# Expert gate and up products as three fp32r products, and attention's product with V on 32-column tiles

**Profile.** One profiled execution on the slowest core, in us unless ns is written; L12 is line 12 of the kernel. 1 busy time (PEld: TensorE's weight loads), 2 busy tenths in 40 slices (PEclk: granted clock), 3 DMA queues, 4 the chain that ended last, 5 costly groups with the idle time before them and its releaser, 6 DMA issues. The chain is left out here.

```text
span 3261.7 us, 35900 instructions
## 1 busy us (share of the span) xinstructions
PE 2459.0 (75%) x10577; PEld 1636.0 (50%) x10577; DVE 1893.5 (58%) x2430; ACT 992.4 (30%) x1600; POOL 979.7 (30%) x582
## 2 busy tenths in 40 slices
PE   7999466666666667672995968999997697099991
PEld 3444222222222222451562757898896576088881
DVE  5777599999999999654003426676674411211113
ACT  4455233333332332301111115555553211023220
POOL 2111366666666666103002003000000111333335
PEclk9999799899998998885997988999998799599996
DMA  3443666674766756346004459533433411567776
GB/s 138 153 153 144 228 220 197 198 230 151 230 204 178 222 179 222 128 161 255 10 19 152 168 184 293 120 66 67 103 87 111 169 66 39 195 208 245 237 240 226
DMA packets 252369, 537.85 MB, mean 165 GB/s; under 512 B 20564, under 2 KB 83300, under 8 KB 251588
## 3 DMA queue, kind: packets, MB, share of 16 engines
q1 hardware_dynamic: 240084, 494.68, 47.3%
q0 software_dynamic: 12144, 41.43, 3.3%
HBM read 376.46 MB, written 159.57 MB: 164 GB/s over the span
## 5 line engine op out<-in xcount | busy, mean ns | idle before, releaser
L596 POOL TENSOR_TENSOR scan_inp<-scan_du,scan_b_bc 128x1024 f32<-128x1024 f32 x256 | 600.7, 2351 | 374.3 <-DVE scan_h L611 319.6
L611 DVE TENSOR_TENSOR_SCAN scan_h<-scan_decay,scan_inp 128x1024 f32<-128x1024 f32 x256 | 582.1, 2279 | 36.2 <-POOL scan_inp L596 35.9
L673 PE MATMUL scan_ps_y<-scan_hc,scan_ident 128*128 128x512 f32 x1024 | 514.2, 626 | 76.2 <-DVE scan_y L623 76.2
L582 ACT ACTIVATE scan_decay<-scan_delta,scan_a_cur 128x1024 f32<-128x1024 f32 x256 | 286.2, 1118 | 640.0 <-DVE scan_h L611 640.0
L655 PE MATMUL scan_ps_c<-scan_cs,scan_sel 96*128 96x512 bf16 x512 | 161.0, 397 | 268.7 <-DVE scan_hc L635 236.1
L635 DVE TENSOR_TENSOR scan_hc<-scan_h,scan_ps_c 128x1024 f32<-128x1024 f32 x256 | 306.1, 1196 | 46.9 <-PE scan_ps_c L655 46.9
L673 PEld LDWEIGHTS scan_ps_y<-scan_hc,scan_ident 128*128 128x128 f32 x1024 | 203.8, 201 | 256.9 <-issue 137.6
L1399 PE MATMUL att_ps_o<-att_pT,att_v 128*128 128x128 f32 x2304 | 304.1, 278 | 0.0
L1399 PEld LDWEIGHTS att_ps_o<-att_pT,att_v 128*128 128x128 f32 x2304 | 281.7, 194 | 1.3 <-issue 0.6
L655 PEld LDWEIGHTS scan_ps_c<-scan_cs,scan_sel 96*128 96x128 bf16 x512 | 34.4, 100 | 477.4 <-DVE scan_hc L635 421.0
L1434 ACT ACTIVATE att_p<-att_sm,att_low 128x128 f32<-128x128 f32 (+7 forms) x256 | 198.9, 777 | 182.8 <-DVE att_low L1471 138.0
(11 more groups left out here) (277 smaller groups left out, 3999.0 us busy)
## 6 DMA issues: line engine op xcount, KB each, us to landing
scan_b_bc<-s_b SPq DMA_DIRECT2D x256, 512.0 KB, 10.6
att_q<-s_q SPq DMA_DIRECT2D x32, 512.0 KB, 13.1
att_kT<-s_k SPq DMA_DIRECT2D x32, 512.0 KB, 14.8
s_xs<-att_zeros POOLq DMA_DIRECT2D x31, 512.0 KB, 11.9
moe_xs<-s_xs SPq DMA_DIRECT2D x31, 512.0 KB, 3.9
moe_wg<-in_wg SPq DMA_DIRECT2D x31, 512.0 KB, 4.0
moe_wu<-in_wu SPq DMA_DIRECT2D x31, 512.0 KB, 4.9
moe_wd<-in_wd SPq DMA_DIRECT2D x31, 512.0 KB, 5.6
```

Source lines behind the costliest of these rows:

```text
L582: nc.scalar.activation(decay[:, n % RD, :], delta[:, b, :], ACT.Exp, scale=a_cur[:, b, n:n + 1]).then_inc(exp_ok, 1)
L596: nc.gpsimd.tensor_tensor(inp[:, n % R, :], du[:, b, :], b_bc[:, k, :], ALU.mult).then_inc(inp_ok, 1)
L611: nc.vector.tensor_tensor_scan(h[:, n % NH_, :], decay[:, n % RD, :], inp[:, n % R, :], 0.0, ALU.mult, ALU.add).then_inc(scan_ok, 1)
L673: last = nc.tensor.matmul(ps_y[:, half * 512:half * 512 + 512], ident[:, :], hc[:, n % R, half * 512:half * 512 + 512], start=(n == 0), st ...
```

**Old kernel.**

- Time, median of 3 runs: 3269.29 us (3262.08 to 3269.7)
- The profiled execution: own time, span: 3263.42 us, 3261.7 us
- Its granted TensorE clock, mean: 0.903 of full speed
- TensorE matmuls, busy: 2459.0 us (75%)
- VectorE, busy: 1893.5 us (58%)
- ScalarE, busy: 992.4 us (30%)
- GpSimd, busy: 979.7 us (30%)

**Reference program.**

```python
# attention: 16 heads of 32, causal
att = jnp.einsum('bhqd,bhkd->bhqk', q, k) / math.sqrt(HEAD_DIM)
att = jnp.where(causal[None, None, :, :], jnp.float32(-1000000000.0), att)
att = jax.nn.softmax(att, axis=-1)
out = jnp.einsum('bhqk,bhkd->bhqd', att, v)
# routed experts: 16, two for each token, hidden width 256
def _swiglu(x, wg, wu, wd):
    return jax.nn.silu(x @ wg) * (x @ wu) @ wd
for e in range(E):
    routed = routed + mask[..., e:e + 1] * _swiglu(x, wg[e], wu[e], wd[e])
```

**Patch.** In attention `v` with its memset and copies goes. The product reads the 32 columns of a head in `v_rows` and writes 32 partitions of the result; the four heads of a query tile are multiplied together, once the transposed weights of all four are in `pT`, which now holds eight units. In the experts wg and wu are split into an fp32r part (ScalarE) and a rest (VectorE), as is the turned input, and gate and up products go through `exact_product`, as the down product does. SyncE's loads wait for the splits. `exact_product`:

The diff, first attention:

```diff
@@ -1258,6 +1258,7 @@
     U = B * UB
     LATE = NQT // 2 * UQ
     NORM = 4
+    NPT = 2 * HG
     SCALE = 1.0 / float(HD) ** 0.5
     HIGH = 3.0e38
     Z_ROWS = 2 * P
@@ -1267,11 +1268,10 @@
         q = s.sb("q", [P, B, HG, L])
         kT = s.sb("kT", [P, B, HG, L])
         v_rows = s.sb("v_rows", [P, B, NQT, P])
-        v = s.sb("v", [P, B, NQT, HG, P])
         sm = s.sb("sm", [P, R, L])
         low = s.sb("low", [P, R])
         p = s.sb("p", [P, R, L])
-        pT = s.sb("pT", [P, 2, NQT, P])
+        pT = s.sb("pT", [P, NPT, NQT, P])
         total = s.sb("total", [P, NORM, HG])
         oT = s.sb("oT", [P, 2, P])
...
@@ -1333,26 +1333,10 @@
 
         @block.gpsimd
         def _(pool):
-            nc.gpsimd.memset(v[:, :, :, :, :], 0.0).then_inc(v_zero, 1)
             nc.gpsimd.memset(zeros[:, :, :], 0.0).then_inc(z_ok, 1)
-            pool.wait_ge(v_zero, Z + 1)
-
-            def place(group, b):
-
-                s.hold(pool, g_in[b], Z + (group + 1) * G_LOADS * 16)
-                for h in range(HG):
-                    c = slice(h * HD, (h + 1) * HD)
-                    nc.gpsimd.tensor_copy(v[:, b, :, h, c], v_rows[:, b, :, c]).then_inc(v_ok, 1)
-
-            for b in range(B):
-                place(0, b)
-
             pool.wait_ge(z_ok, Z + 1)
             with pool.Fori(0, N_TILES * SLOT_TILE // Z_ROWS) as i:
                 nc.gpsimd.dma_start(rows(a["s_xs"], i * Z_ROWS, Z_ROWS), zeros[:, :, :]).then_inc(z_out, 16)
-            with pool.Fori(1, NHG) as i:
-                for b in range(B):
-                    place(i, b)
             pool.wait_ge(z_out, N_TILES * SLOT_TILE // Z_ROWS * 16)
 
         @block.tensor
...
@@ -1378,26 +1362,25 @@
                     pe.wait_ge(exp_ok, Z + i * U + u + R + 1)
                     for half in range(t // 4 + 1):
                         if half == 0:
-                            pe.wait_ge(e0_ok, Z + i * U + u)
+                            pe.wait_ge(e0_ok, Z + i * U + u + R)
                         else:
                             pe.wait_ge(e1_ok, Z + late(i, u))
                         for k in range(4 * half, min(4 * half + 4, t + 1)):
                             last = nc.tensor.transpose(ps_t[:, half, k % 4, :], p[:, u % R, k * P:(k + 1) * P], ident[:, :])
                         last.then_inc((t0_full, t1_full)[half], 1)
 
-                def weigh(u):
-                    b, t, h = unit(u)
-                    if h == 0:
-
-                        pe.wait_ge(norm_ok, Z + (i * B + b) * NQT + t + NORM - 1)
-                        if t == 0:
-                            pe.wait_ge(v_ok, Z + (i * B + b + 1) * HG)
-                    pe.wait_ge(e0_ok, Z + i * U + u + 1)
+                def weigh(n):
+                    b, t = n // NQT, n % NQT
+
+                    pe.wait_ge(norm_ok, Z + i * B * NQT + n + NORM - 1)
+                    pe.wait_ge(e0_ok, Z + i * U + (n + 1) * UQ + R)
                     if t >= 4:
-                        pe.wait_ge(e1_ok, Z + late(i, u) + 1)
+                        pe.wait_ge(e1_ok, Z + late(i, n * UQ) + UQ)
                     for k in range(t + 1):
-                        last = nc.tensor.matmul(ps_o[:, t % 2, 0:P], v[:, b, k, h, :], pT[:, u % 2, k, :],
-                                                start=(h == 0 and k == 0), stop=(h == HG - 1 and k == t))
+                        for h in range(HG):
+                            c = slice(h * HD, (h + 1) * HD)
+                            last = nc.tensor.matmul(ps_o[c, t % 2, 0:P], v_rows[:, b, k, c], pT[:, (n * UQ + h) % NPT, k, :],
+                                                    start=(k == 0), stop=(k == t))
                     last.then_inc(pv_ok, 1)
 
                 def turn_back(n):
...
@@ -1410,11 +1393,11 @@
                     if u + AHEAD + 1 < U:
                         score(u + AHEAD + 1)
                     turn(u)
-                    if u:
-                        weigh(u - 1)
-                    if u >= UQ and u % UQ == 2:
+                    if u >= UQ and u % UQ == 0:
+                        weigh(u // UQ - 1)
+                    if u >= UQ and u % UQ == 3:
                         turn_back(u // UQ - 1)
-                weigh(U - 1)
+                weigh(U // UQ - 1)
                 turn_back(U // UQ - 1)
 
         @block.scalar
...
 
                 def read_out(n):
 
-                    act.wait_ge(pv_ok, Z + i * U + (n + 1) * UQ + R)
+                    act.wait_ge(pv_ok, Z + i * B * NQT + n + 1 + 2)
                     nc.scalar.copy(oT[:, n % 2, :], ps_o[:, n % 2, 0:P]).then_inc(oT_ok, 1)
 
                 for u in range(AHEAD):
@@ -1448,9 +1431,9 @@
                     if t >= 4:
 
                         act.wait_ge(t1_full, Z + late(i, u) + 1)
-                        act.wait_ge(pv_ok, Z + i * U + u + R - 1)
-                        nc.scalar.copy(pT[:, u % 2, 4:t + 1, :], ps_t[:, 1, 0:t - 3, :]).then_inc(e1_ok, 1)
-                    if u >= UQ and u % UQ == 1:
+                        act.wait_ge(pv_ok, Z + i * B * NQT + u // UQ + 1)
+                        nc.scalar.copy(pT[:, u % NPT, 4:t + 1, :], ps_t[:, 1, 0:t - 3, :]).then_inc(e1_ok, 1)
+                    if u >= UQ and u % UQ == 2:
                         read_out(u // UQ - 1)
                 read_out(U // UQ - 1)
...
-            nc.vector.nop().then_inc(pv_ok, R)
+            nc.vector.nop().then_inc(pv_ok, 2)
+            nc.vector.nop().then_inc(e0_ok, R)
...
@@ -1495,8 +1479,8 @@
                     n = min(t + 1, 4)
 
                     dve.wait_ge(t0_full, Z + i * U + u + 1)
-                    dve.wait_ge(pv_ok, Z + i * U + u + R - 1)
-                    nc.vector.tensor_copy(pT[:, u % 2, 0:n, :], ps_t[:, 0, 0:n, :]).then_inc(e0_ok, 1)
+                    dve.wait_ge(pv_ok, Z + i * B * NQT + u // UQ + 1)
```

Then the experts (the order of the first loads and the last tiles is left out):

```diff
         ident = s.sb("ident", [P, P])
-        wg = s.sb("wg", [P, W, KD, I_E])
-        wu = s.sb("wu", [P, W, KD, I_E])
+        wgu = s.sb("wgu", [P, W, 2, KD, I_E])
+        wgu_hi = s.sb("wgu_hi", [P, W, 2, KD, I_E])
+        wgu_lo = s.sb("wgu_lo", [P, W, 2, KD, I_E])
         wd = s.sb("wd", [P, W, KI, D])
         xs = s.sb("xs", [P, W, ST, D])
-        xT = s.sb("xT", [P, W, KD, SLOT_TILE])
+        xT_hi = s.sb("xT_hi", [P, W, KD, SLOT_TILE])
+        xT_lo = s.sb("xT_lo", [P, W, KD, SLOT_TILE])
...
+            def after_turn(j, w):
+
+                if not fixed(j) or j + W < N_TILES:
+                    s.hold(sp, t_full, Z + (j + 1) * 2)
+                    load_x(j + W, w)
+
+            def after_gu_split(j, w):
+                if not fixed(j) or j + W < N_TILES:
+                    s.hold(sp, w_lo_ok, Z + (j + 1) * 2)
+                    load_gu(j + W, w)
+
+            def after_d_split(j, w):
+                if not fixed(j) or j + W < N_TILES:
+                    s.hold(sp, wd_lo_ok, Z + j + 1)
+                    load_d(j + W, w)
 
             def store(j, w):
                 s.hold(sp, y_read, Z + (j + 1) * ST + ST)
                 sp.dma_start(rows(a["s_ys"], j * SLOT_TILE, SLOT_TILE), y[:, w, :, :]).then_inc(y_out[w], 16)
...
+            def step(j, w):
+                after_gu_split(j + 2, w)
+                after_turn(j + 2, w)
+                after_d_split(j + 1, 1 - w)
+                store(j, w)
...
-            def gates_and_ups(j, w, n):
+            def gates_and_ups(j, w):
                 pe.wait_ge(t_read, Z + (j + 1) * 2 + 2)
-                pe.wait_ge(w_in[w], Z + (n + 1) * 32)
 
                 pe.wait_ge(h_ok, Z + j + 1)
-                for ps, wt, done in ((ps_g, wg, g_full), (ps_u, wu, u_full)):
+                xT = [(xT_hi[:, w, k, :], xT_lo[:, w, k, :]) for k in range(KD)]
+                for g, (ps, done) in enumerate(((ps_g, g_full), (ps_u, u_full))):
+                    pe.wait_ge(w_lo_ok, Z + j * 2 + g + 1)
                     for m in range(KI):
-                        for k in range(KD):
-                            last = nc.tensor.matmul(ps[:, w, m * SLOT_TILE:(m + 1) * SLOT_TILE], wt[:, w, k, m * P:(m + 1) * P],
-                                                    xT[:, w, k, :], start=(k == 0), stop=(k == KD - 1))
+                        c = slice(m * P, (m + 1) * P)
+                        last = exact_product(nc, ps[:, w, m * SLOT_TILE:(m + 1) * SLOT_TILE],
+                                             [(wgu_hi[:, w, g, k, c], wgu_lo[:, w, g, k, c]) for k in range(KD)], xT)
                     last.then_inc(done, 1)
...
+            def split_gu(j, w, n):
+
+                act.wait_ge(w_in[w], Z + (n + 1) * 32)
+                if not fixed(j) or j >= W:
+                    act.wait_ge(u_full, Z + j - 1)
+                for g in range(2):
+                    nc.scalar.copy(wgu_hi[:, w, g, :, :].bitcast(F32R), wgu[:, w, g, :, :]).then_inc(w_hi_ok, 1)
+
+            def turned(j, w):
+
+                if not fixed(j) or j >= W:
+                    act.wait_ge(u_full, Z + j - 1)
+                for kk in range(2):
```

(145 more changed lines are left out.)

**Predicted.** The prediction took TensorE to bound both attention and the routed experts. It summed 3269 - 34 (experts) - 75 (attention) = 3160 us, with a range of 3085 to 3260 us.

**Outcome.** The kernel now needs 3.4% less time.

The changed kernel takes 3154.38 us (median of 4 runs, 3152.64 to 3160.15) against 3265.75 us for the kernel before (median of 4), measured beside it: a ratio of 0.966, 95% interval 0.9642 to 0.9677. Its profiled execution took 3155.07 us, with a span of 3153.3 us and a mean granted clock of 0.895.

The account below looks back on a forecast made before the run.

Parts of the forecast that it names:

- two of its terms: Whole kernel: 34 us less among the routed experts and 75 us less in attention.
- TensorE bounds both stages: Kernel before: TensorE busy 418 of 438 us in attention and 332 of 351 us among the routed experts.
- the two gains add: Whole kernel: 34 us from the experts and 75 us from attention both come off 3269 us.
- the 48 fp32r products of a tile: Experts: three fp32r products at 0.125 us replace 0.45 us; 6.0 us a tile for 7.2, 37 us less over 31 tiles.
- The splits: Experts: ScalarE's added work is 3.1 us a tile and VectorE's 2.0 us, both staying under TensorE's 10 us.
- Those of the first tile: Experts: the first tile's splits cost about 3 us.
- the experts' whole term: Routed experts: 37 us less from products, about 3 us for the first tile's splits, net 34 us less.
- two column tiles to overlap: Attention's product with V: a head's two records share a tile, so an overlap of two rather than four.
- an overlap of two: Attention: the product's about 280 us halved, TensorE falling to some 360 us; the stage 75 us less, 508 to 433.
- a full overlap of four: Attention: with four tiles overlapping, VectorE would bound the stage at about 400 us.
- The way to the other side: Attention: tiles do not overlap, bursts starve VectorE, some 60 us more, kernel about 3295 us; chance of slower 0.16.
- attention's term: Attention: 75 us less, from 508 to 433 us.

**Why the time was forecast well and two of its terms were not.**

The main cause of the gain is the overlap of attention's products with V on different 32-column tiles. The kernel went from 3265.75 to 3154.38 us, and 60 of these 111 us are attention's: with the change made in attention alone the kernel took 3207.93 us against 3268.29. The same matmuls in an order that keeps to one column tile for a whole head took 3272.65 us, so the order of these matmuls is worth about 118 us: without it attention loses what the experts gain. A further record of this product costs 0.109 us with one tile in turn, 0.054 with two and 0.027 with four, while each lasts about 0.28 us in all three.

- The prediction said that TensorE bounds both stages and that the two gains add. That the gains add held: attention was 69.1 us shorter and began 12.7 us late, the experts were 52.1 us shorter, and the spans differ by 108.4 us. That TensorE bounds them held for the kernel before; in the changed attention it was busy 375 of 443 us, and in the middle query tiles VectorE set the pace.
- It said that the 48 fp32r products of a tile save 1.2 us and so 37 us in all. Between undisturbed tiles the period fell from 10.54 to 9.38 us, which is 36 us over 31 tiles. A product came every 0.12 us where 0.125 was estimated, so 5.8 us a tile in place of 6.0; the f32 products took 6.9 us and not 7.2, as a group of sixteen records is followed by the next after 3.45 us and not after the 3.6 to the end of its last record. The two errors are alike and nearly cancel. The splits stayed hidden behind the other tiles' products, as forecast: ScalarE was busy 190 and VectorE 129 of the stage's 303 us. Those of the first tile cost 3.0 us, as the prediction had it.
- It made the experts' whole term 34 us, and it was 52.1. The step that failed is that TensorE's waits among the experts were not counted. The kernel before asked for the gate and up weights only once the down weights had been split, and TensorE then waited for them at the head of a tile. With the new attention in place and f32 products among the experts, early gate and up loads took the kernel from 3207.93 to 3197.84 us and the experts' stage from 353.0 to 343.9 us. The changed kernel's order of loads does this in passing. Against the kernel with early loads and f32 products it also spares 1.6 us of waits that were left between tiles, and 7.2 us at the last tile: there the last down product waits 0.21 in place of 5.85 us for GpSimd, as ScalarE takes up the last gate before it reads out the down product, and it runs at the higher clock.
- It expected two column tiles to overlap, because the two records of one f32 product share a tile. This step failed: four overlapped, two records of a product or not. The Trainium skill, "TensorEngine Tiling (Array Packing)", section "Tiling Modes", Key Properties, says that different tiles can run weight loads and matmuls in parallel; the trace agrees, with 0.109, 0.054 and 0.027 us a record.
- It took 75 us off attention for an overlap of two, from 508 us (512.3 between the first score and the last result) to 433. This size failed as well, the other way: two tiles in turn gave 481.5 us, 31 less than before, and four gave 443.2 us where the prediction had about 400 for a full overlap. The stage was sized by the busy totals of its engines. VectorE's total is 349 us, but it still waits at the small query tiles, where every step is short and hangs on the one before, at the start of each group, and behind each burst. Only in the middle query tiles is it busy 93% of the time. The Trainium skill, "TensorEngine Tiling (Array Packing)", section "PSUM Bottleneck", says that once tiling has made TensorE faster, copies out of PSUM may become the bottleneck; the trace agrees here, as VectorE's mask pass and its copy of the transposed weights, both read from PSUM, are most of what fills those 93%. In the 20 us around the start of the second group (2085 to 2105 us) it is busy 8.85. TensorE's clock was left out of the sum as well. It was at the lower of its two levels (0.50 of full speed, 1.2 GHz) at the start of each of the four groups, after a gap between groups in which TensorE had little work (busy 1.41 us from 2085 to 2090 us), for some 65 us in all where the kernel before had some 35; both are estimates from granted clocks in stretches of 4 us. How much of the missing time is the clock's and how much the short dependent steps' was not separated.
- It did not see that the removal of GpSimd's memset and copies also removed a wait. The zeroing of the routed rows had stood behind the first loads of V, and without that it began at 1943.7 us in place of 1990.1 and competed with attention's first loads, so that TensorE's wait for them grew from 34.7 to 45.4 us. That is 10.7 of the 12.7 us by which the first score came later; the other 2.0 lie in code ahead of attention that is the same in both kernels. With the zeroing held until these loads had landed, and nothing else changed, this wait was 34.5 us and the kernel took 3145.19 us, 9 to 11 us less.
- The way to the other side that it named, no overlap and bursts that starve VectorE, is real. With one tile in turn attention took 562.7 us, 50 more than before, near the 60 forecast. It did not happen because the change loops over the heads innermost.

So 3160 us came out near 3154.38 because errors cancelled: attention's term was 19 us too large (75 against the 56.4 us that reached the end) and that of the experts 18 us too small (34 against 52.1).

**What to carry to other kernels.**

Products that use only 32 columns of the array can run four at a time, but only if matmuls next to each other in the program are on different column tiles: put the tile in the innermost loop. Size a stage's new length from where its other engines wait, stretch by stage, and not from their busy totals. When work is deleted, look for what had waited for it: here a store that had been late by accident came early and cost 9 to 11 us. And when a product gets faster, see whether its operands already came just in time.

**What the runs showed of the hardware.**

- The overlap holds for f32 products that leave two records each, and the cost of one more record goes down with the number of tiles in turn, with one, two and four, as 0.109, 0.054 and 0.027 us.
- Before 41 of the changed kernel's 64 bursts of 32-column products TensorE's weight loads stand still for 0.16 or 0.17 us with nothing to wait for, and before the first full-width load behind 44 of them for 0.20 us; the orders with one and with two tiles in turn show the same gaps. The weight loads of the full-width product had 0.6 us of such idle time in the whole stage. If every burst had both gaps, 64 of them would be about 24 us without a weight load; this is an estimate, and what of it lengthens the stage is not shown, as the rows of the matmuls overlap most of these gaps. The Trainium skill, "TensorEngine Tiling (Array Packing)", section "Tiling Modes", says that a change of tiling mode drains the engine, which agrees with a gap on both sides of most bursts; no run here varied the number of switches.
- The mean granted clock in attention was 0.93 where it had been 0.97, with TensorE's matmuls busy 375 of 443 us in place of 489 of 512. The lower level lies at the starts of the groups: from 2085 to 2105 us the mean is 0.59, and over 12 us in the middle query tiles it is 1.00. What it cost was not tried.
